# Attention scores in two 1024-column PSUM buffers, row maxima in two 512-column buffers

## The diff under test

Scores: one buffer is two banks (1024 columns, the whole group of four key tiles), banks 0-1 and 2-3; each group has one exponential. Maxima: one buffer is one bank (512 columns), banks 4 and 5; there are 16 reductions per head where there were 8, and ten of them run two heads ahead where five (of 1024) did. TensorE's order within a group becomes score (four matmuls), maxima, mix, (shift), maxima.

```diff
-SK = 2
+SK = GK
-MAXW = 2 * BANK
+MAXW = BANK
 NMAX = TT * (S // MAXW)
-AHEAD = 5
+AHEAD = 10
...
         def max_banks(k):
-            return 4 - 2 * (k % 2)
+            return 4 + k % 2
+        def score_banks(n):
+            return psum[:, 2 * (n % 2):2 * (n % 2) + 2, :].rearrange("p b n -> p (b n)")
...  ScalarE, head
-                    nc.scalar.activation(pbuf[:, g % NBUF, n % 2 * BANK:(n % 2 + 1) * BANK], bank(n % 2),
-                                         ACT.Exp, scale=SCALE).then_inc(probs, 1)
-                    if n == 2 and not first:
+                    nc.scalar.activation(pbuf[:, n % NBUF, :], score_banks(n), ACT.Exp, scale=SCALE).then_inc(probs, 1)
+                    if n == 1 and not first:
                         finish(g0 - 1)
...  VectorE, head_max
-                b = max_banks(k)
-                nc.vector.tensor_reduce(mx[:, u % 2, k:k + 1], psum[:, b:b + 2, :].rearrange("p b n -> p (b n)"), AX.X,
+                nc.vector.tensor_reduce(mx[:, u % 2, k:k + 1], bank(max_banks(k)), AX.X,
                                         ALU.max).then_inc(max_part, 1)
...  VectorE, head
                 if left >= 2:
-                    head_max(g0 + 2, u, 0)
+                    for k in range(2):
+                        head_max(g0 + 2, u, k)
                 if left >= 1:
                     max_first_part(g0 + 1, u + 1)
                     if not first:
                         normalise(g0 - 1, u + 1, head - 1)
                     max_second_part(g0 + 1, u + 1)
                 if left >= 2:
-                    head_max(g0 + 2, u, 1)
+                    for k in range(2, 4):
+                        head_max(g0 + 2, u, k)
                 if left >= 1:
                     stack_shift(g0 + 1, head + 1)
                 if left >= 2:
-                    for k in range(2, AHEAD):
+                    for k in range(4, AHEAD):
                         head_max(g0 + 2, u, k)
...  TensorE, maxima
-                if 0 in halves:
-                    if k == 0:
-                        pe.wait_ge(k_in[u], 48 * (NBUF * layer + it + 1))
-                    if k >= 2 or not (isinstance(g0, int) and g0 == 0):
-                        pe.wait_ge(max_part, NMAX * g0 + k - 1)
-                for i in halves:
-                    last = mm(bank(max_banks(k) + i), ...)
+                if k == 0:
+                    pe.wait_ge(k_in[u], 48 * (NBUF * layer + it + 1))
+                if k >= 2 or not (isinstance(g0, int) and g0 == 0):
+                    pe.wait_ge(max_part, NMAX * g0 + k - 1)
+                mm(bank(max_banks(k)), ...).then_inc(max_ps, 1)
...  TensorE, mix
-                pe.wait_ge(probs, SCORES * g0 + 2 * (g + 1))
+                pe.wait_ge(probs, SCORES * g0 + g + 1)
...  TensorE, attend
                 for g in range(GROUPS):
-                    d, k = divmod(AHEAD + g, NMAX)
-                    d += 1
+                    if g < GROUPS - 1:
+                        score(layer, it, u, g + 1)
+                    elif left >= 1:
+                        score(layer, *ahead[1], 0)
                     for i in range(2):
-                        if g < GROUPS - 1:
-                            score(layer, it, u, 2 * (g + 1) + i)
-                        elif left >= 1:
-                            score(layer, *ahead[1], i)
+                        d, k = divmod(AHEAD + 2 * g + i, NMAX)
+                        d += 1
                         if left >= d:
-                            maxima(layer, *ahead[d], k, [i])
+                            maxima(layer, *ahead[d], k)
                         if i == 0:
                             if g >= 1:
                                 mix(layer, it, u, g - 1)
                             elif not first:
                                 mix(layer, it if u else it - 1, (u - 1) % NBUF, GROUPS - 1)
                             if g == 5 and left >= 1:
                                 shift(layer, *ahead[1])
```

More of the change, by code:

```diff
@@ L668, in head @@
                     act.wait_ge(scored, SCORES * g0 + n + 1)
-                    g = n // 2
-                    if n % 2 == 0 and not (isinstance(g0, int) and GROUPS * g0 + g < NBUF):
-                        act.wait_ge(mixed, GROUPS * g0 + g - NBUF + 1)
-                    nc.scalar.activation(pbuf[:, g % NBUF, n % 2 * BANK:(n % 2 + 1) * BANK], bank(n % 2),
-                                         ACT.Exp, scale=SCALE).then_inc(probs, 1)
-                    if n == 2 and not first:
+                    if not (isinstance(g0, int) and GROUPS * g0 + n < NBUF):
+                        act.wait_ge(mixed, GROUPS * g0 + n - NBUF + 1)
+                    nc.scalar.activation(pbuf[:, n % NBUF, :], score_banks(n), ACT.Exp, scale=SCALE).then_inc(probs, 1)
+                    if n == 1 and not first:
                         finish(g0 - 1)
@@ L1372, in turn_weights, with maxima @@
                 last.then_inc(vo_ps, 1)
-            def maxima(layer, it, u, k, halves=range(MAXW // BANK)):
+            def maxima(layer, it, u, k):
                 head = 4 * it + u
@@ L1378, in maxima @@
                 t, c = k // (NMAX // TT), k % (NMAX // TT)
-                if 0 in halves:
-                    if k == 0:
-                        pe.wait_ge(k_in[u], 48 * (NBUF * layer + it + 1))
-                    if k >= 2 or not (isinstance(g0, int) and g0 == 0):
-                        pe.wait_ge(max_part, NMAX * g0 + k - 1)
-                for i in halves:
[L1386 to L1389, removed]
+                if k == 0:
+                    pe.wait_ge(k_in[u], 48 * (NBUF * layer + it + 1))
+                if k >= 2 or not (isinstance(g0, int) and g0 == 0):
+                    pe.wait_ge(max_part, NMAX * g0 + k - 1)
+                mm(bank(max_banks(k)), qst[0:ROWS, bass.ds(head, 1), t * P:(t + 1) * P].squeeze(1),
+                   kst[0:ROWS, u, c * MAXW:(c + 1) * MAXW]).then_inc(max_ps, 1)
             def shift(layer, it, u):
@@ L1412, in score @@
                     k = SK * n + j
-                    last = mm(psum[:, n % 2, j * T:(j + 1) * T],
+                    last = mm(score_banks(n)[:, j * T:(j + 1) * T],
                               kst[0:STACK, u, k * P:(k + 1) * P], qst[0:STACK, bass.ds(head, 1), :].squeeze(1))
@@ L1510, in attention @@
                 pe.wait_ge(quads_zeroed, layer + 1)
-                for n in range(2):
-                    score(layer, 0, 0, n)
+                score(layer, 0, 0, 0)
                 for it in rounds(pe, H // NBUF):
```

## The computation

```python
q = (query @ Wq).reshape(b, nq, H, HD).transpose(0, 2, 1, 3)
k = (key @ Wk).reshape(b, nk, H, HD).transpose(0, 2, 1, 3)
v = (value @ Wv).reshape(b, nk, H, HD).transpose(0, 2, 1, 3)
attn = jnp.einsum('bhqd,bhkd->bhqk', q, k) * SCALE
attn = jax.nn.softmax(attn, axis=-1)
x = jnp.einsum('bhqk,bhkd->bhqd', attn, v)
```

## Baseline

| | before |
|---|---|
| median of 3 runs | 764.37 us (762.51 to 767.23) |
| the profiled execution | 769.84 us, span 768.1 us |
| TensorE (PE) busy | 701.1 us, 91% |
| VectorE (DVE) busy | 540.7 us, 70% |
| ScalarE (ACT) busy | 429.6 us, 56% |
| mean granted TensorE clock | 0.938 of full speed |
| chain that ended last | PE 81%, DVE 9%, DMA 4%, ACT 3% |
| 200 to 213 us, in the first attention | PE 13.00 us busy, DVE 10.94, ACT 9.49, granted clock 1.00 |

### One profiled run, no edit

One profiled execution on the slowest core, in us unless ns is written; L12 is line 12 of the kernel. 1 busy time (PEld: TensorE's weight loads), 2 busy tenths in 40 slices (PEclk: granted clock), 3 DMA queues, 4 the chain that ended last, 5 costly groups with the idle time before them and its releaser, 6 DMA issues.

```text
span 768.1 us, 14476 instructions
## 1 busy us (share of the span) xinstructions
PE 701.1 (91%) x5281; PEld 408.3 (53%) x5281; DVE 540.7 (70%) x836; ACT 429.6 (56%) x776; POOL 63.8 (8%) x84
## 2 busy tenths in 40 slices
PE   4999996999999999985877999999999959589997
PEld 4878871344444444434653444444444425279997
DVE  4767675788888888804548788888888443567774
ACT  3535540477777777760413677777777735236663
POOL 2212130000000000000000000000000060300000
PEclk9999996799999999995967999999999988779999
DMA  6395589042323247390000232323230020022440
GB/s 198 104 258 189 170 253 165 6 81 48 78 49 77 50 73 146 94 254 9 1 0 0 43 68 59 69 57 71 52 73 11 1 83 0 1 82 84 166 162 15
DMA packets 46010, 65.27 MB, mean 85 GB/s; under 512 B 12032, under 2 KB 37256, under 8 KB 42888
## 3 DMA queue, kind: packets, MB, share of 16 engines
q1 hardware_dynamic: 45960, 64.60, 33.4%
HBM read 51.28 MB, written 13.24 MB: 84 GB/s over the span
## 4 chain that ended last, share of the span: by engine, by line
PE 81%; DVE 9%; DMA 4%; ACT 3%; issue 2%; SPq 1%; POOL 0%; DVEq 0%; ACTq 0%
PE psum L1268 78%; DVE mx L973 3%; DMA arena<-in_ctx 1%; ACT pbuf L673 1%; PE psum L1287 1%; DMA k_parts<-arena 1%; DVE pbuf L1100 1%; DMA arena<-k_parts 1%; PE psum L1319 1%; DMA q_parts<-qsp 1%; SPq L406 0%; DVE rs L856 0%; DVE x L1057 0%; DVE rs L865 0%; DVE stats L847 0%
## 5 line engine op out<-in xcount | busy, mean ns | idle before, releaser
L973 DVE TENSOR_REDUCE mx<-psum 128x1 f32<-128x1024 f32 x256 | 312.0, 1224 | 72.3 <-PE psum L1268 70.1
L673 ACT ACTIVATE pbuf<-psum 128x512 f32<-128x512 f32 x512 | 284.6, 596 | 135.4 <-PE psum L1268 134.7
L1268 PE MATMUL psum<-arena,qst 96*128 96x512 bf16 x512 | 199.1, 399 | 9.3 <-DMA arena<-k_parts 4.7
L1268 PE MATMUL psum<-qst,arena 98*128 98x256 bf16 (+1 forms) x1024 | 199.3, 278 | 1.3 <-ACT pbuf L673 0.9
L1268 PE MATMUL psum<-pbuf,vst 128*17 128x256 f32 x2048 | 161.3, 387 | 0.3
L1268 PEld LDWEIGHTS psum<-qst,arena 98*128 98x128 bf16 x1024 | 79.5, 101 | 134.1 <-ACT pbuf L673 91.5
L1268 PEld LDWEIGHTS psum<-pbuf,vst 128*17 128x17 f32 x2048 | 34.0, 95 | 80.7 <-issue 68.3
L1268 PEld LDWEIGHTS psum<-arena,qst 96*128 (+1 forms) x512 | 49.0, 99 | 28.8 <-DVE mx L973 13.8
L559 POOL COPY vst<-values 128x512 f32<-128x512 f32 (+1 forms) x32 | 20.5, 644 | 470.5 <-PE psum L1268 467.9
L643 ACT ACTIVATE arena<-psum,zero_col 128x512 bf16<-128x512 f32 x16 | 11.0, 688 | 37.2 <-PE psum L1268 37.2
L1268 PE MATMUL psum<-x_hi,expert_hi 128*128 128x256 f32 x144 | 30.6, 295 | 0.1
(11 more groups left out here) (196 smaller groups left out, 906.8 us busy)
## 6 DMA issues: line engine op xcount, KB each, us to landing
k_parts<-arena SPq DMA_DIRECT2D x16, 768.0 KB, 4.0
arena<-k_parts SPq DMA_DIRECT2D x32, 384.0 KB, 5.1
arena<-k_parts SPq DMA_DIRECT2D x32, 256.0 KB, 5.6
arena<-in_ctx SPq DMA_DIRECT2D x8, 512.0 KB, 5.0
arena<-k_parts SPq DMA_DIRECT2D x32, 128.0 KB, 5.7
expert_raw<-in_L_ffn_gate_w SPq DMA_DIRECT2D x4, 512.0 KB, 3.7
expert_raw<-in_L_ffn_up_w SPq DMA_DIRECT2D x4, 512.0 KB, 4.6
expert_raw<-in_L_ffn_down_w SPq DMA_DIRECT2D x4, 512.0 KB, 5.6
```

The source lines that it names most:

```text
L673: nc.scalar.activation(pbuf[:, g % NBUF, n % 2 * BANK:(n % 2 + 1) * BANK], bank(n % 2), ACT.Exp, scale=SCALE).then_inc(probs, 1)
L973: nc.vector.tensor_reduce(mx[:, u % 2, k:k + 1], psum[:, b:b + 2, :].rearrange("p b n -> p (b n)"), AX.X, ALU.max).then_inc(max_part, 1)
L1268: return nc.tensor.matmul(o, lhsT, rhs, start=start, stop=stop, **k)
```

## A guess before measuring

The prediction took TensorE to bound the attention stretches, with a new stall once per head on a buffer VectorE had not read. It summed 764.4 + 23 (stalls) + 1 (first heads) = 788 us, range 777 to 798.

## On the chip

The edit cost 2.8% of the run time.

The changed kernel takes 786.11 us (median of 4 runs, 782.83 to 788.41) against 763.98 us before (4 runs, 762.51 to 767.23): a ratio of 1.028, 95% interval 1.0224 to 1.0337, or 22.1 us more. The profiled execution took 788.13 us with a span of 786.4 us. The forecast was 788 us.

A forecast was written before the change was run, and what follows sets the result against it.

The forecast's parts named there:

- ScalarE and VectorE had slack in the attention: Attention stretches: waits stay on TensorE without a break, so fewer, wider exponentials are worth nothing by themselves.
- twice as many reductions still fit: VectorE in attention: reductions double from 256 to 512, 0.69 us each for 512 columns; a pair still fits a group.
- the copy of the shift closes a path: Next head's shift: buffer 4 stays unread until VectorE's copy is done, while TensorE wants it for maximum 6; about 0.8 us.
- the stall at 0.83 us in 28 heads: Heads with two successors, 14 of 16 in two layers: TensorE waits for buffer 4, 28 x 0.83 = 23 us.
- The start of the copy: VectorE at the next head's shift: the copy starts 0.46 us after the shift matmul's start.
- The step from the reduction's end to TensorE's matmul: After the reduction of buffer 4: about 0.1 us for the signal and the weight load.
- 1 us for the first heads: First head's sixteen reductions, before any score: about 1 us added in all.
- The way it named to a time that is not slower: Earlier copy, 0.6 us reduction, 0.05 us saved per group: 764 us; chances: within 1% 0.11, faster by over 1% 0.05.

## Review

### Why the prediction was right

The prediction was 788 us for a measured 786.11, with the mechanism named ahead. The main cause of the slowdown is a stall of TensorE once per head: the maximum it computes next needs a PSUM bank that VectorE has not read yet, because a copy that still waits stands ahead of that reduction in VectorE's order. That is 0.64 to 0.76 us in each of 28 heads, 19.8 us of the 22.1. The terms of the sum were less exact than their total. Point by point:

1. *It said that ScalarE and VectorE had slack in the attention, so the wide exponential is worth nothing there by itself.* This holds in the steady part: with the stall taken out (the copy moved, see 3) and the exponential of 1024 columns kept, the kernel took 766.38 us, ratio to before 1.0006 (0.9978 to 1.0034), and a head 12.67 to 12.84 us for 12.77. It was too strong at the ends. In the last head of an attention no maxima are left and ScalarE counts: at the end of the second attention the chain of waits passes through six exponentials before the change (605 to 620 us), and through one at the same place of the changed kernel (625 to 639 us). From the last copy of the shift to ScalarE's copy of that head's output either attention took 12.91 us before (607.58 to 620.49 in the second) and 12.00 us after (627.36 to 639.36). That is 1.8 us back, which the sum had not.

2. *It said that twice as many reductions still fit.* They do: one of 512 columns took 689 ns (0.69 us had been estimated) where one of 1024 took 1224, so a pair costs 1.38 us of a group of about 1.6, and neighbours overlap a little. With sixteen reductions per head in a harmless order a head takes 12.67 to 12.84 us, as the 12.77 before. The Trainium skill, "VectorE: DVE Perf Modes", in its section on the TRN2 errata, gives (N+151)/0.96 ns for a float32 tensor_tensor add of N columns. Taken as an estimate for these reductions out of PSUM, which are another operation, it gives 691 and 1224 ns; the trace agrees within 2 ns.

3. *It said that the copy of the shift closes a path.* This is the main cause, shown three ways. Of the sixteen maxima that a head's 512-column matmuls give (0 to 15), VectorE reduces 0 to 3, does the copy of the shift, then reduces maximum 4; TensorE issues maximum 4 ahead of the shift and soon wants its bank back for maximum 6. With the copy moved behind maximum 4 in VectorE's order, and nothing else touched, the time fell from 786.11 to 766.38 us. With the maxima's half of the change alone, and the scores as they were, the loss was all there (795.18 us). With the shift matmul moved behind one more maximum in TensorE's order, it came 0.41 us later, and each head became 0.41 us longer (795.73 us in all). In the trace of the changed kernel the VectorE queue sits idle for 0.76 us with a full bank behind the copy at its head. The Trainium skill, "TensorE: Matmul & The Clock Gate", in the section on the array of 32x32 sub-arrays, says that VectorE's queue is strictly first in, first out. The trace agrees, with VectorE idle for 0.76 us beside a full bank.

4. *It sized the stall at 0.83 us in 28 heads, 23 us.* There are 28 such heads (14 stalls in the first attention's chain of waits), but the stall is 0.64 us in 12 of them (a head of 13.41 us for 12.77) and 0.76 us in the 16 that run inside the hardware loop (13.53): 12 x 0.64 + 16 x 0.76 = 19.8 us. The mis-sized terms are two. The start of the copy was taken as 0.46 us after the shift; before the change VectorE was busy until just then, so that figure was an upper bound, and the copy starts 0.31 us after the shift outside the loop and 0.44 us inside it. The step from the reduction's end to TensorE's matmul was an estimate of about 0.1 us; it is 0.05 us in the chain of waits of the changed kernel (206.88 to 206.93 us).

5. *It gave 1 us for the first heads, whose reductions all come before any score.* The sixteen took 11.05 us where eight had taken 9.42 in the first attention, and 11.72 where they had taken 9.14 in the second (410.11 to 421.83 us, 402.70 to 411.84): 4.2 us. This term was too small by 3 us. With the 19.8 of the stalls and the 1.8 given back at the ends the sum is 22.2 us, beside 22.1 between the medians. The two profiled executions themselves have spans only 18.3 us apart, as the one before (769.84 us) was slower than its kernel's median; 2.9 of the missing 3.9 us lie between the two attentions, where the change does nothing (56.45 us before, 53.57 after, from the first residual addition to the first reduction of the second attention). So the forecast's total came close partly by luck: it had the stalls 3 us too large, the first heads 3 us too small, and the ends not at all.

These rows are the first reductions of the program in VectorE's timeline, first of the kernel before:

```profile
123.07 9.42 DVE L973 TENSOR_REDUCE mx<-psum 128x1 f32<-128x1024 f32 x8 [8.94 <-PE psum L1268]
```

and of the changed kernel:

```profile
122.36 11.05 DVE L974 TENSOR_REDUCE mx<-psum 128x1 f32<-128x512 f32 x16 [9.04 <-PE psum L1271]
```

One reduction of 1024 columns costs 9.42 / 8 = 1.18 us there, two of 512 cost 1.38. In the second attention TensorE has six other matmuls ahead of each of the first maxima, which the sum also left out. Before the change that put 1.10 us between two maxima (402.06 to 403.16 us), which fits under a reduction of 1.22; in the changed kernel it puts 0.87 us between two reductions of 0.69 (410.11 to 410.98), so VectorE waits 0.18 us each time.

6. *The way it named to a time that is not slower* wanted a copy much sooner after the shift, a reduction of 0.6 us and 0.05 us saved in each of 256 groups by whole score groups. The copy was sooner by 0.02 to 0.15 us only, the reduction was 0.69 us, and without the stall a head is as long as before.

### What to carry to other kernels

A buffer of half the size is wanted back sooner: here after one group, where it had been two. Before halving one, walk once through the reader's order and look for an instruction that waits for something the writer issues *after* filling the buffer; here that was one small copy ahead of the fifth of sixteen reductions, and it cost 19.8 of the 22.1 us, while the reductions' doubled count cost nothing in the steady heads and 4.2 us at the start of the two attentions. An engine with 28% of its time free can still be the one that stalls another, and the cure may be a swap of two lines in its program.

### What the runs showed that was not expected

The same copy starts later in the hardware loop. The chain of waits shows steps of VectorE's queue in front of it there (0.07 us at L1000, 205.60, and two of 0.04 us at L973 behind it), and none in the heads outside the loop; that they are the reason was not tried. In the heads outside the loop the copy starts 0.31 us after the shift (178.47 to 178.78 us in the timeline of the changed kernel), in it 0.44 us (205.28 to 205.72). While VectorE was busy this stayed hidden: before the change all heads took 12.76 or 12.77 us, in and out of the loop. On the path it costs 0.13 us per head.

A small matmul can start earlier behind one neighbour than behind another. Straight behind the mix the shift started 0.46 us after the mix did, while a maximum in that place starts 0.55 to 0.56 us after it (207.25 to 207.81 us, the changed kernel); behind a maximum, the shift itself came 0.32 us after that maximum where scores come 0.22 us after it. Moving it by one matmul cost 0.41 us and not 0.22.

Fewer exponentials, worth nothing while the maxima run, are worth the same fixed amount at the end of each attention. From the last copy of the shift to ScalarE's copy of the last head's output it is 12.91 us in both attentions of the two kernels with exponentials of 512 columns (the one before, and the one with the maxima's half of the change alone), and 12.00 us in both attentions of the three with 1024 (the changed kernel, and the two with one step of its order moved).
